# Routed-row sends of a transformer layer: issued one step nearer to the group they belong to, split in two on GpSimd, with index columns of their own for each group

**Trace summary.** The page is one execution under the profiler, slowest core; times in us unless marked ns, Lnnn a source line. Parts: engine busy times, 40 slices in busy tenths (PEclk is TensorE's granted clock), DMA queues, the critical chain, the costliest instruction groups (busy, mean ns, idle before and its releaser), DMA issues. The chain is left out here.

```text
span 1606.3 us, 37357 instructions
## 1 busy us (share of the span) xinstructions
PE 1236.9 (77%) x11477; PEld 959.9 (60%) x11478; DVE 950.3 (59%) x2836; ACT 759.0 (47%) x1481; POOL 910.2 (57%) x1156
## 2 busy tenths in 40 slices
PE   4789888888848898988889888851579898988700
PEld 1566666666635676767666767641458777767600
DVE  2777777777734787888878878843122222222267
ACT  0222322222326787778777877630233443444245
POOL 5556556565431358888878878767325444444523
PEclk9999999999978999999999999975699999999955
DMA  4444444443210011111111111110162555535289
GB/s 131 140 140 140 140 141 151 142 150 137 96 67 1 28 42 55 67 63 48 40 40 40 36 35 36 63 35 9 36 205 77 177 165 166 187 99 174 74 300 328
DMA packets 77954, 168.62 MB, mean 105 GB/s; under 512 B 15303, under 2 KB 45814, under 8 KB 75760
## 3 DMA queue, kind: packets, MB, share of 16 engines
q1 hardware_dynamic: 53456, 118.10, 20.8%
q0 software_dynamic: 24352, 48.72, 10.0%
HBM read 92.00 MB, written 87.88 MB: 112 GB/s over the span
## 5 line engine op out<-in xcount | busy, mean ns | idle before, releaser
L607 POOL DMA_INDIRECT slots<-b_rows,b_sidx x256 | 259.6, 1014 | 75.6 <-issue 71.1
L1298 POOL DMA_INDIRECT back<-c_yl,c_dl x101 | 98.2, 972 | 160.7 <-DVE c_yl L1260 126.6
L912 DVE TENSOR_REDUCE b_mxp<-b_s 128x16 f32<-128x2048 f32 x64 | 146.7, 2293 | 39.6 <-PE b_s L641 39.3
L200 POOL DMA_INDIRECT a_emb<-in_table,a_idx x128 | 134.3, 1049 | 59.7 <-issue 32.1
L1226 ACT ACTIVATE c_ht<-c_ph,c_b 128x128 f32<-128x128 f32 x256 | 73.0, 368 | 165.6 <-PE c_ph L1182 165.5
L798 ACT ACTIVATE b_et<-b_s 128x2048 f32<-128x2048 f32 x64 | 119.2, 1863 | 3.2 <-PE b_s L656 3.2
L1156 PE MATMUL c_ph<-c_xtl,w 128*128 128x384 f32 (+2 forms) x264 | 94.0, 507 | 14.6 <-DVE c_xtl L1251 13.9
L1218 ACT ACTIVATE c_htl<-c_ph,c_b 128x384 f32<-128x384 f32 (+2 forms) x132 | 75.8, 587 | 58.2 <-PE c_ph L1156 55.3
L319 ACT ACTIVATE a_v<-a_vpre 128x512 f32<-128x512 f32 x64 | 37.6, 630 | 131.2 <-DVE a_vpre L383 131.2
L223 POOL TENSOR_TENSOR h_all<-a_u,a_hb 128x512 f32 (+1 forms) x32 | 40.8, 1274 | 103.8 <-DVE a_hb L370 103.8
L656 PE MATMUL b_s<-b_qa,b_kp 32*128 32x128 f32 x2048 | 75.8, 285 | 27.2 <-DVE b_mxp L912 26.9
(11 more groups left out here) (174 smaller groups left out, 3355.5 us busy)
## 6 DMA issues: line engine op xcount, KB each, us to landing
w<-in_w SPq DMA_DIRECT2D x64, 576.0 KB, 4.9
slots<-a_zrow SPq DMA_DIRECT2D x64, 528.0 KB, 3.4
back<-b_zeros SPq DMA_DIRECT2D x16, 1024.0 KB
d_got<-back SPq DMA_DIRECT2D x32, 512.0 KB, 5.8
out<-d_res POOLq DMA_DIRECT2D x32, 256.0 KB, 5.4
c_x<-slots SPq DMA_DIRECT2D x64, 66.0 KB
slots<-b_rows,b_sidx POOLq DMA_INDIRECT x256, 2.2
c_xl<-slots SPq DMA_DIRECT2D x16, 198.0 KB, 4.5
```

The source lines that it names most:

```text
L200: nc.gpsimd.indirect_dma_start(emb[par][:, t, :], None, ins["table"], bass.IndirectOffsetOnAxis(ap=idx[par][:, t:t + 1], axis=0), bounds_c ...
L607: nc_g.indirect_dma_start(ins["slots"], bass.IndirectOffsetOnAxis(ap=sidx[d8 % 2][:, 2 * t + kk:2 * t + kk + 1], axis=0), rows[d8][:, t, k ...
L912: V.tensor_reduce(mxp[:, 16:16 + 4 * P].rearrange("p (k r z) -> p r k z", k=4, z=32)[:, :, :, 0], p_s[:].rearrange("p (r k j) -> p r k j", ...
L1298: nc.gpsimd.indirect_dma_start(ins["back"], bass.IndirectOffsetOnAxis(ap=index, axis=0), rows, None, bounds_check=2 * TOKENS - 1, oob_is_e ...
```

**Timings so far.**

| what | value |
|---|---|
| time, median of 3 runs | 1605.37 us (1605.05 to 1606.05) |
| the profiled execution, its own time / its span | 1608.49 us / 1606.3 us |
| busy: PE / DVE / ACT / POOL | 1236.9 (77%) / 950.3 (59%) / 759.0 (47%) / 910.2 (57%) us |
| POOL busy, 720 to 880 us (phase 2, steady) | 128.27 of 160 us |
| PE / DVE / ACT busy in the same stretch | 140.85 / 131.73 / 124.25 us |
| L607, the sends, x256 | 259.6 us busy, 1014 ns each; idle before them 75.6 us |
| first and last send of phase 2 | 586.6 and 1130.1 us |

**Task.**

```python
def _L0_ffn_ref(x, ...):                       # x: 128 sequences x 128 tokens x 128
    x1 = layernorm(x, ln1_g, ln1_b)
    ...                                        # q, k, v, softmax over 128 keys, 8 heads
    x = x + attn_out
    x2 = layernorm(x, ln2_g, ln2_b).reshape(B * S, H)
    T = B * S
    E = wr.shape[1]                            # 64 experts
    C = CAP_FACTOR * (T * TOP_K // E)          # 1024 places each
    probs = jax.nn.softmax(x2 @ wr, axis=-1)
    gate_v, gate_i = jax.lax.top_k(probs, TOP_K)
    gate_v = gate_v / jnp.sum(gate_v, axis=-1, keepdims=True)
    ef = gate_i.reshape(-1)
    oh = jax.nn.one_hot(ef, E, dtype=x2.dtype)
    pos = jnp.sum((jnp.cumsum(oh, axis=0) - oh) * oh, axis=1).astype(jnp.int32)
    keep = (pos < C).astype(x2.dtype)
    tok = jnp.repeat(x2, TOP_K, axis=0) * keep[:, None]
    buf = jnp.zeros((E, C, H), x2.dtype).at[ef, posc].add(tok)
    h = jax.nn.gelu(jnp.einsum('ech,ehf->ecf', buf, w1) + b1[:, None, :])
    y = jnp.einsum('ecf,efh->ech', h, w2) + b2[:, None, :]
    ...                                        # gathered back, weighed, added
```

**Modification.** The sends of group z move from step z+8 to step z+7, the step in which VectorE makes their positions. Three of the eight are issued between the first and the second root, after a wait for the positions; the other five between the second root and the residual sum. `sidx` holds columns for every group, so VectorE no longer waits for earlier sends. GpSimd's pipeline has 39 steps in place of 40; the other engines keep 39 (their argument is now LAG, which is 7).

```diff
--- before.py
+++ after.py
@@ -471,7 +471,7 @@
         pm = sb("pm", [P, G * 2, E])
         pos = sb("pos", [P, G * 2])
         slot = sb("slot", [P, G * 2])
-        sidx = several("sidx", [P, G * 2], I32)
+        sidx = sb("sidx", [P, SEQS * 2], I32)
         gap = sb("gap", [P, SEQS])
         far = sb("far", [P, SEQS * 2])
         egap = sb("egap", [P, SEQS])
@@ -497,7 +497,8 @@
             sem(x) for x in ("egap", "gate", "counted", "zeros_made", "zeroed"))
         scattered = [sem(f"scattered{i}") for i in range(4)]
         LOADS = 5
-        LAG = 8
+        LAG = 7
+        AHEAD = 3
         SCATTERS = 2 * G
         M_EVEN, M_ODD, ONE_EVEN, ONE_ODD = range(4)
 
@@ -552,7 +553,15 @@
                 def body(i, quad, ph, on):
                     f, c5 = i - 5, (ph - 5) % 2
                     r, c6, d6 = i - 6, (ph - 6) % 2, (ph - 6) % 4
-                    z, d8 = i - 8, (ph - 8) % 4
+                    z, d7 = i - 7, (ph - 7) % 4
+
+                    def scatter(some):
+                        for at in some:
+                            nc_g.indirect_dma_start(
+                                ins["slots"],
+                                bass.IndirectOffsetOnAxis(ap=sidx[:, z * 2 * G + at:z * 2 * G + at + 1], axis=0),
+                                rows[d7][:, at // 2, at % 2, :], None, bounds_check=SLOTS - 1,
+                                oob_is_err=False).then_inc(scattered[d7], 16)
                     if on(6):
                         pool.wait_ge(n2_done, r + 1)
                         settle(pool, s)
@@ -579,6 +588,11 @@
                         nc_g.tensor_tensor(rs[b][:, 2:4, :], rs[b][:, 0:2, :],
                                            nm[:].rearrange("p (a t) -> p a t", a=1).to_broadcast([P, 2, G]),
                                            ALU.mult).then_inc(rs_done, 1)
+                    if on(7):
+                        pool.wait_ge(slot_done, z + 1)
+                        pool.wait_ge(rows_done, 2 * z + 2)
+                        settle(pool, s)
+                        scatter(range(AHEAD))
                     if on(5):
                         pool.wait_ge(mv2_done, G * f + G)
                         after(pool, rs2_done, f)
@@ -592,23 +606,14 @@
                         pool.wait_ge(pow2_done, f + 1)
                         settle(pool, s)
                         nc_g.tensor_tensor(rs2[c5][:, 1, :], rs2[c5][:, 0, :], nm2[:], ALU.mult).then_inc(rs2_done, 1)
-
+                    if on(7):
+                        settle(pool, s)
+                        scatter(range(AHEAD, SCATTERS))
+                    if on(5):
                         pool.wait_ge(xa_done, f + 1)
                         settle(pool, s)
                         hs = s.h[:, bass.ds(f * G, G), :]
                         nc_g.tensor_tensor(hs, xa[c5][:], hs, ALU.add).then_inc(sum_done, 1)
-
-                    if on(8):
-                        pool.wait_ge(slot_done, z + 1)
-                        pool.wait_ge(rows_done, 2 * z + 2)
-                        settle(pool, s)
-                        for t in range(G):
-                            for kk in range(2):
-                                nc_g.indirect_dma_start(
-                                    ins["slots"],
-                                    bass.IndirectOffsetOnAxis(ap=sidx[d8 % 2][:, 2 * t + kk:2 * t + kk + 1], axis=0),
-                                    rows[d8][:, t, kk, :], None, bounds_check=SLOTS - 1,
-                                    oob_is_err=False).then_inc(scattered[d8], 16)
 
                 every_group(body, LAG)
 
@@ -776,7 +781,7 @@
                     if on(4):
                         turn_out(1)
 
-                every_group(body, LAG - 1)
+                every_group(body, LAG)
 
             @block.scalar
             def _(act):
@@ -993,9 +998,7 @@
                         V.tensor_scalar(far[:, bass.ds(o * 2 * G, 2 * G)], pos[:], float(CAP), float(NOWHERE),
                                         ALU.is_ge, ALU.mult).then_inc(spot_done, 1)
                         dve.wait_ge(spot_done, 2 * o + 2)
-                        if on(9):
-                            dve.wait_ge(scattered[(ph - 9) % 4], (quad + (ph - 9) // 4 + 1) * (16 * SCATTERS))
-                        V.tensor_tensor(sidx[(ph - 7) % 2][:], slot[:], far[:, bass.ds(o * 2 * G, 2 * G)],
+                        V.tensor_tensor(sidx[:, o * 2 * G:(o + 1) * 2 * G], slot[:], far[:, bass.ds(o * 2 * G, 2 * G)],
                                         ALU.add).then_inc(slot_done, 1)
                     if on(5):
                         dve.wait_ge(xa_done, f + 1)
```

**Effect.** The kernel now needs 1.0% more time.

The change makes the kernel slower: 1623.19 us (median of 4 runs, 1621.36 to 1623.93) against 1605.21 us, a ratio of 1.0103 with a 95% interval of 1.0085 to 1.0121 (the plain quotient of the two medians is 1.0112). The profiled execution took 1621.36 us, its span is 1619.6 us.

The account below looks back on a forecast made before the run. The prediction took GpSimd to bound phase 2. From 1605.4 us it took 10.3 for the drain, added 1 for one more step and took 2 for steady steps and lost waits: 1594 us, range 1588 to 1602 us.

Parts of the forecast that it names:

- What bounds the kernel: Phase 2: GpSimd sets the pace, a steady step of 17.86 us with only issue gaps between its operations.
- The work stays, so the steady step stays: GpSimd's steady step in phase 2: no send or arithmetic is taken away, so the steady steps gain little.
- Does the loop close: Normalisation, positions, three sends, second root in phase 2: a loop of 16.7 us, under GpSimd's 17.86 us by 1.2 us.
- The way to the other side: GpSimd waits about 0.5 us a step for positions; 27 steps cost 13 us, time about 1608 us; slower had 0.09.
- The drain: End of phase 2, GpSimd alone: one set of eight sends fewer is left, so the end comes about 10.3 us earlier.
- VectorE's wait for earlier sends: VectorE in phase 2: 1.17 us in the step shown is removed, giving little in steady steps since GpSimd is full.
- The sum: Whole kernel: 1605.4 - 10.3 + 1 - 2 = 1594 us.
- one more step at GpSimd's pace: Start of the sends in phase 2: they begin one step earlier, which costs about +1 us.
- the steady steps and lost waits: Steady steps of phase 2, with VectorE's waits gone: perhaps 1 to 2 us back, entered as -2.

**Why the prediction was wrong.**

**The main cause.** The change is slower because the sends are split into two runs. GpSimd paces the steady steps of the pipeline and has no slack. The one run of eight sends of the kernel before starts 0.17 us behind the residual sum; each of the two runs of the change starts behind the last operation of a root, on average 0.69 and 0.62 us after its end. With these two starts, and with a row or payload copy that now coincides with a VectorE operation in every step and takes some 0.5 us longer in it, the step went from 18.03 to 19.24 us. Over 22 steps that is 26.6 us, more than the drain of the pipeline gave back (12.8 us). With the split alone put on the kernel before, the time rose by 1.07% (1625.2 us); with the split alone taken out of the change it was 1583.3 us, 1.3% under the kernel before.

**What bounds the kernel: right.** The prediction said that GpSimd goes from one operation to the next with only issue gaps. In both kernels the parts of its step, durations and short gaps, add up to the step (18.02 and 19.24 us).

**The work stays, so the steady step stays: the step that failed.** The prediction counted the operations of a step, found none added, and even put 1 to 2 us of the steady steps on the side of the gain. On an engine that is full, the gaps between operations are part of the price, and they depend on what stands before what. The rows read showed that gaps differ by neighbour: the first send starts 0.17 us after the sum, later ones 0.30 us after one another. What a send behind a root costs, no row of the kernel before shows; that term should have widened the range instead of being taken as zero. Measured: 0.90 us a step for the starts and sends, 0.29 us for the copies. With the eight sends in one run between the second root and the sum the step was 18.32 us, 0.48 us more than with that run behind the sum (17.84 us): that is one such start, 0.67 in place of 0.17 us.

**Does the loop close: right, but not the question.** The loop of normalisation, positions, three sends and second root was put at 16.7 us (its terms as written, 10.6, 3.9 and 2.1, make 16.6) against GpSimd's 17.86 us. The positions were ready in every steady step: GpSimd's idle time ended with them 4 times, 5.5 us in all, each time in the drain (1045 to 1096 us).

**The way to the other side: the wrong mechanism.** As the strongest case against itself the prediction named 0.5 us a step of waiting for positions, and 1608 us. The 1.2 us a step that came were no wait for positions. With the sends just as near but in one run the kernel was the faster one, so meeting VectorE in the same step cost nothing in the steady steps.

**The drain: right in kind, too small.** One set of eight sends fewer at the end was put at 10.3 us. In the change the drain is 12.8 us shorter; without the split, 20.8 us. Of that, 10.1 us lie behind the last second root (44.8 to 34.7 us), which is the set. Nearly all the rest goes with VectorE's wait for earlier sends, which the prediction had as worth little: in the drain it held back the statistics for which GpSimd's second root waits. With index columns of their own alone, at the old distance, the drain was 10.2 us shorter and the kernel took 1593.7 us, 0.9% less than before.

**The sum.** Predicted: -10.3 us for the drain, +1 for one more step at GpSimd's pace, -2 for the steady steps and lost waits. Measured to the last send: +3.2 up to the first root of group 9, +26.6 in 22 steady steps, -12.8 in the drain, +17.0 us together; the time rose by 18.0 us. No part of the change accounts for the first of these by itself: with the sends as near but in one run it was -1.1 us, with the split at the old distance -2.9 us.

What stays open: why a send behind a root starts so late. It is not that the operation before it is short, since sends behind a 0.20 us copy start after 0.16 us. The traces fit a preparation of some 0.85 us that begins when GpSimd's last wait ends and that later work can hide, but no run tried it. The signal to a semaphore that the program gives ahead of each run is not the cause, since it also stands ahead of the runs that start after 0.17 us. That VectorE's operation is what slows the copies rests on the overlaps (all 73 slow ones); it was not tried by moving that operation.

**What to carry to other kernels.**

On the engine that sets the pace, moving an operation is not free: count its step by start times, gaps included, and ask for each new neighbourhood what the gap will be. In this kernel the indirect sends were cheapest in one run behind work that needed no wait of its own (the sum, or a copy), and dear right behind the last link of a chain in which each operation waits for the one before; a split in two that shortened a wait for others here cost 1.2 us a step, while the same sends one step nearer in one run gained 1.3%. A wait of an engine off the critical path was worth little in the full steps and 10 us in the drain, where the pacing engine began to wait for that engine.

**What the runs showed of the hardware that was not expected.**

- The first indirect send of a run on GpSimd began 0.17 us after the sum (1.27 us) and 0.16 us after a copy of 0.20 us, but 0.62 to 0.69 us, on average, after the last operation of a root (0.20 us), which had itself waited for the one before it; the following sends began 0.30 us after one another, most 0.97 us long, the first 1.1 us.
- A 128x512 f32 copy on GpSimd took 0.63 us, and 0.99 to 1.16 us when a VectorE product of two operands in SBUF was under way at its start; a 128x8 copy went from 0.20 to 0.67 to 0.72 us in the same way. VectorE's product too was longer when it began during GpSimd's sum or copy (up to 1.62 in place of 0.68 us).
